# Recurrent layer with a hard-choice gate: order of the first projection, sums of the layer norm in PSUM, convolution inside the choose blocks, eight slots for the final product

**Profiler page.** The page is one execution under the profiler, slowest core; times in us unless marked ns, Lnnn a source line. Parts: engine busy times, 40 slices in busy tenths (PEclk is TensorE's granted clock), DMA queues, the critical chain, the costliest instruction groups (busy, mean ns, idle before and its releaser), DMA issues.

```text
span 2617.9 us, 28967 instructions; the slowest of 8 cores (2594.4 to 2617.9 us)
## 1 busy us (share of the span) xinstructions
PE 2408.7 (92%) x10256; PEld 1970.7 (75%) x10256; DVE 994.6 (38%) x1312; ACT 634.5 (24%) x860; POOL 664.7 (25%) x279
## 2 busy tenths in 40 slices
PE   5789959999999999999999999999999989755986
PEld 3568747888888888888888888888888868644865
DVE  5667662322221221232222223133222227831684
ACT  2443111112112112111211211211121136511650
POOL 2443232222212222222221222222222123211321
PEclk8779979999999999999999999999999999867998
DMA  8666871111111111111111101111112123354236
GB/s 228 192 217 187 199 188 48 46 40 45 41 41 57 33 49 45 45 41 41 49 41 41 57 33 49 49 41 41 41 49 73 49 85 100 102 175 129 78 100 201
DMA packets 85535, 220.14 MB, mean 84 GB/s; under 512 B 9488, under 2 KB 9616, under 8 KB 85392
## 3 DMA queue, kind: packets, MB, share of 16 engines
q1 hardware_dynamic: 71568, 193.11, 24.7%
q10 hardware_dynamic: 13824, 25.17, 3.1%
HBM read 176.30 MB, written 41.94 MB: 83 GB/s over the span
## 4 chain that ended last, share of the span: by engine, by line
PE 71%; DVE 10%; DMA 10%; issue 3%; ACT 2%; SPq 1%; POOL 1%; DVEq 0%; ACTq 0%; POOLq 0%
PE pg L489 36%; PE pg L491 35%; DMA sm<-xaD 3%; DMA w<-wall 2%; DMA outT<-sm 2%; DVE sm L935 2%; DVE sm L866 2%; DVE sm L942 1%; DMA sm<-gD 1%; DVE sm L928 1%; DVE sm L925 1%; DVE q L946 1%; POOL b L789 1%; ACT b L568 1%; DVE pg L920 1%
## 5 line engine op out<-in xcount | busy, mean ns | idle before, releaser
L489 PE MATMUL pg<-q,b 128*128 128x512 f32 x5120 | 2037.5, 398 | 148.4 <-DVE sm L956 57.8
L491 PE MATMUL pg<-q,b 128*128 128x512 f32 x5120 | 2027.8, 396 | 0.0
L489 PEld LDWEIGHTS pg<-q,b 128*128 128x128 f32 x5120 | 984.9, 192 | 374.0 <-issue 168.2
L491 PEld LDWEIGHTS pg<-q,b 128*128 128x128 f32 x5120 | 985.3, 192 | 206.7 <-issue 1.5
L789 POOL TENSOR_TENSOR b<-w,b 128x1024 fp32r<-128x1024 f32 x216 | 531.5, 2464 | 1868.2 <-ACT b L568 1868.2
L568 ACT ACTIVATE b<-w 128x1024 fp32r<-128x1024 f32 x216 | 228.3, 1057 | 922.0 <-PE pg L491 757.7
L904 DVE COPY_PREDICATED sm<-msk,pg 128x512 f32<-128x512 uint8 x224 | 165.2, 737 | 654.3 <-ACT pg L641 654.3
L888 DVE SCALAR_TENSOR_TENSOR msk<-pg,selbd,sm 128x512 uint8<-128x512 f32 x192 | 144.2, 751 | 436.3 <-PE pg L491 436.3
L641 ACT ACTIVATE pg<-pg,vecsb 128x512 f32<-128x512 f32 x224 | 148.3, 662 | 634.4 <-PE pg L491 634.4
L776 POOL TENSOR_TENSOR w<-w,w 128x1024 f32<-128x1024 f32 x56 | 134.8, 2407 | 40.2 <-DMA w<-wall 40.2
L891 DVE SCALAR_TENSOR_TENSOR sm<-pg,selbd,sm 128x512 f32<-128x512 f32 x160 | 118.7, 742 | 0.0
(11 more groups left out here) (51 smaller groups left out, 532.6 us busy)
## 6 DMA issues: line engine op xcount, KB each, us to landing
w<-wall SPq DMA_DIRECT2D x224, 512.0 KB, 3.7
sm<-xT SPq DMA_DIRECT2D x64, 256.0 KB, 6.6
sm<-xN SPq DMA_DIRECT2D x16, 512.0 KB, 6.7
xaD<-sm ACTq DMA_DIRECT2D x32, 256.0 KB, 5.7
ggD<-sm ACTq DMA_DIRECT2D x32, 256.0 KB, 4.4
pcD<-sm SPq DMA_DIRECT2D x32, 256.0 KB, 4.4
gD<-sm ACTq DMA_DIRECT2D x32, 256.0 KB, 2.5
sm<-ggD SPq DMA_DIRECT2D x32, 256.0 KB, 3.8
```

Source lines behind the costliest of these rows:

```text
L489: tensor.matmul(bank[:, :], b1[r][:, k * P:(k + 1) * P], cols(x1, k), start=(k == 0), stop=False)
L491: return tensor.matmul(bank[:, :], b2[r][:, k * P:(k + 1) * P], cols(x2, k), start=False, stop=(k == KC - 1))
```

**Old kernel.**

| | before |
|---|---|
| time, median of 3 | 2623.94 us (2618.08 to 2817.37) |
| the profiled execution | 2619.49 us, span 2617.9 us |
| cores of that execution | 2594.4 to 2617.9 us |
| PE busy | 2408.7 us, 92% of the span |
| DVE, ACT, POOL busy | 994.6, 634.5, 664.7 us |
| DMA | 220.14 MB, mean 84 GB/s |

**Task.**

```python
xn = layernorm(x)                                  # over the 1024 channels
gate, xa = split(einsum('btc,ec->bte', xn, w_in))
xc = causal_depthwise_conv4(xa) + b_conv
forget, inp = split(einsum('bte,fe->btf', xc, w_gates) + b_gates)
alpha = exp(-8 * softplus(forget_base) * sigmoid(forget))
u = sqrt(1 - alpha**2 + 1e-6) * sigmoid(inp) * xc
h_t = alpha_t * h_(t-1) + u_t                      # scan over the positions
s = einsum('bte,ce->btc', gelu(gate) * h, w_out)
logits = einsum('bsi,ki->bsk', xn, sel_w)          # 1024 outputs x 8 choices
comp = einsum('bsi,noi->bsno', xn, comp_w) + comp_b
g = silu(comp at the choice with the largest logit)
out = x + s * g
```

**Change tried.** The units of the first projection get another order, with 36 units in place of 48 for the same 64 groups. The layer norm reads x once, channels on the partitions: VectorE adds up x and x squared (squares from ScalarE) in two PSUM banks, one matmul each with a matrix of 1/1024 makes the mean and the mean square, and the second copy of x (xN) is no longer read. The scaled x stands in PSUM. VectorE does one tile of the convolution after every third unit of the choose blocks. Stage 2 uses eight banks. The recurrence takes xc from HBM in place of putting it together from its halves, keeps two of its products in PSUM, and copies the carry only where the first half ends. In the final product, the loads of g and x have eight slots each, start during the recurrence, and the stores are issued by ScalarE.

```diff
-for _tiles in ((0,), (1,), (2, 3)):
-    for _m in range(8):
-        UNITS.append(("xa", 0, _m, _tiles, _m))
-    for _m in range(8):
-        UNITS.append(("gate", 0, _m, _tiles, 8 + _m))
+for _kind, _ms, _tiles in (("xa", range(8), (0,)), ("gate", range(4), (0,)),
+                           ("gate", range(4, 8), (0, 1)), ("gate", range(4), (1, 2)),
+                           ("xa", range(8), (1, 2, 3)), ("gate", range(4, 8), (2, 3)),
+                           ("gate", range(4), (3,))):
+    for _m in _ms:
+        UNITS.append((_kind, 0, _m, _tiles, _m + (8 if _kind == "gate" else 0)))
...
+    BANK.append(_g % (4 if _u < U_SC else 8 if _u < U_W2[0] else 6))
...
 def load_g(q):                      # SyncE, before: load_out, four slots
+                if p < 4:
+                    sync.wait_ge(a_e2, 16 * (h + 1))
+                elif p < 8:
+                    sync.wait_ge(v_scan, 16 * (h + 1))
+                else:
+                    sync.wait_ge(v_o2, q - 7)
...
 def load_x(q):
+                if p < 4:
+                    sync.wait_ge(v_scan, 16 * (h + 1))
+                elif p < 8:
+                    sync.wait_ge(v_y, 16 * (h + 1))
+                else:
+                    sync.wait_ge(d_out[q % 8], 16 * (q // 8))
...
-                if 33 <= u < 49:
-                    conv_io(2 * (u - 33))
-                    conv_io(2 * (u - 33) + 1)
+                c, late = divmod(u - U_SC - 5, 3)
+                if late == 0 and 0 <= c < 32:
+                    conv_io(c)
...
 def ln_rows(t):                     # TensorE; after groups 6, 16 and 26 for tiles 1 to 3
-                tensor.wait_ge(v_dg, 8 * (t + 1))
+                tensor.wait_ge(a_sc, 2 * (t + 1))
+                tensor.matmul(S1P, meanw[:, :], S1S, start=True, stop=True).then_inc(t_ln, 1)
+                tensor.matmul(S2P, meanw[:, :], S2S, start=True, stop=True).then_inc(t_ln, 1)
...
+            def store_out(h, m):    # ScalarE
+                for tt in range(2):
+                    q = 16 * h + 2 * m + tt
+                    t = 2 * h + tt
+                    scalar.wait_ge(v_o2, q + 1)
+                    scalar.dma_start(out=rows(outT, m, t * TT, (t + 1) * TT), in_=OX(q),
+                                     ).then_inc(d_out[q % 8], 16)
...
+            def ln_sums(t):         # VectorE
+                for k in range(1, KC):
...
+                    vector.tensor_tensor(S1P, S1P, HB(c), OP.add).then_inc(v_s1, 1)
...
+                    vector.tensor_tensor(S2P, S2P, SQ(k), OP.add).then_inc(v_s2, 1)
...
-                    vector.tensor_tensor(HB(c), HB(c), pg[7][:, :],
-                                         OP.mult).then_inc(v_xs, 1)
+                    vector.tensor_tensor(XS(c), HB(c), S2P, OP.mult).then_inc(v_xs, 1)
...
 def recur(h, k, tt):
-                vector.scalar_tensor_tensor(xr, f32(cols(q1[tt], k)), S - 1.0,
-                                            f32(cols(q2[tt], k)), OP.mult,
-                                            OP.add).then_inc(v_xr, 1)
...
-                vector.tensor_tensor(SI(j), SI(j), xr, OP.mult).then_inc(v_u, 1)
+                vector.tensor_tensor(SI(j), ut, XC(r), OP.mult).then_inc(v_u, 1)
...
-            for c in range(4 * KC):
-                conv(c)
             vector.wait_ge(v_init, 8)
-            for s in range(2):
-                vector.wait_ge(d_pcs[s], 16 * 16)
             for u in range(U_SC, U_W2[0] - 1):
                 if UNITS[u][0] == "sel":
                     compare(u)
                 elif UNITS[u][2] > 0:
                     for t in range(NT):
                         choose(u, t)
+                c, late = divmod(u - U_SC - 6, 3)
+                if late == 0 and 0 <= c < 32:
+                    conv(c)
...
+                if h == 0:
+                    for k in range(KC):
+                        xc2(2, k)
                 for m in range(8):
...
                     combine(h, m, 0)
                     combine(h, m, 1)
```

More of the change, by code:

```diff
@@ L79 @@
 GBEG = [0] + GEND[:-1]
+G_SC = GBEG[U_SC]
+BANK = []
+for _g, (_u, _t) in enumerate(GROUPS):
+    BANK.append(_g % (4 if _u < U_SC else 8 if _u < U_W2[0] else 6))
+PREV = []
+for _g in range(len(GROUPS)):
+    _p = [_h for _h in range(max(0, _g - 8), _g) if BANK[_h] == BANK[_g]]
+    PREV.append(_p[-1] if _p else None)
+FIRST = {}
+for _u in range(U_SC):
+    for _t in UNITS[_u][3]:
+        FIRST.setdefault(_t, _u)
 EV = {}
@@ L85 @@
 NEV = len(EV)
-CONV = ([(0, _k) for _k in range(8)]
-        + [(1, _k) for _k in range(8)]
-        + [(_t, _k) for _k in range(8) for _t in (2, 3)])
+CONV = [(_t, _k) for _t in range(NT) for _k in range(8)]
 def build():
@@ L140, in HB, with SQ, XS @@
         def HB(c):
[L141 to L145, removed]
+            return slot(c % 16)
         def EVS(e):
             return slot(16 + e % NE)
-        DGR, DGM = w0[:, 0:TT], w0[:, TT:2 * TT]
+        def SQ(k):
+            return slot(19 + k % 2)
+        S1S, S2S = w0[:, 0:TT], w0[:, TT:2 * TT]
+        S1P, S2P = pg[4][:, :], pg[5][:, :]
+        def XS(c):
+            return pg[6 + c % 2][:, :]
         def XL(c):
-            return sm[:, 768 * (c % 2):768 * (c % 2) + 515]
+            lo = 14 * TT + 768 * (c % 2)
+            return sm[:, lo:lo + 515]
         def PC(c):
-            return slot(3 + c % 2)
+            return slot(8 + c % 2)
         def M(t):
@@ L192, in GG, with XC, OG, OX @@
             return slot(16 + r % 2)
[L194 to L198, removed]
+        def XC(r):
+            return slot(18 + r % 2)
+        def OG(q):
+            return slot(q % 8)
+        def OX(q):
+            return slot(8 + q % 8)
         d_w = [sem(f"d_w{i}") for i in range(NW)]
         d_wz, d_vec = sem("d_wz"), sem("d_vec")
-        d_xn = [sem(f"d_xn{i}") for i in range(4)]
-        d_hb = [sem(f"d_hb{i}") for i in range(12)]
+        d_hb = [sem(f"d_hb{i}") for i in range(16)]
         d_ev = [sem(f"d_ev{i}") for i in range(NE)]
@@ L302, in load_xl @@
                 if c == 0:
-                    sync.wait_ge(v_xn, 8 * NT)
+                    sync.wait_ge(v_xs, 8 * NT)
+                    for s in range(NE):
+                        sync.wait_ge(d_ev[s], 16 * ((NEV - s + NE - 1) // NE))
                 if c >= 2:
@@ L347, in load_gg, with load_xc, load_g @@
                                ).then_inc(d_gg[r % 2], 16)
-            def load_out(q):
+            def load_xc(r):
+                h, q = divmod(r, 16)
+                k, tt = divmod(q, 2)
+                t = 2 * h + tt
+                if r >= 2:
+                    sync.wait_ge(v_u, r - 1)
+                sync.dma_start(out=XC(r), in_=rows(pcD, k, t * TT, (t + 1) * TT),
+                               ).then_inc(d_xc[r % 2], 16)
+            def load_g(q):
                 h, p = divmod(q, 16)
@@ L353, in load_out, with load_x @@
                 if p < 4:
[L354 to L362, removed]
+                    sync.wait_ge(a_e2, 16 * (h + 1))
[3 more added lines that the diff above has]
+                    sync.wait_ge(v_o2, q - 7)
+                sync.dma_start(out=OG(q), in_=rows(gD, m, t * TT, (t + 1) * TT),
+                               ).then_inc(d_g[q % 8], 16)
+            def load_x(q):
                 h, p = divmod(q, 16)
@@ L378, in _, with load_gates @@
+                sync.dma_start(out=OX(q), in_=rows(xT, m, t * TT, (t + 1) * TT),
+                               ).then_inc(d_x[q % 8], 16)
+            def load_gates(r):
+                load_xc(r)
+                load_gg(r)
             sync.dma_start(out=vecs[:, :], in_=vecs_d[:, :]).then_inc(d_vec, 16)
[L379 to L382, removed]
+            for c in range(8):
                 load_hb(c)
-            load_w(1)
@@ L385, in _ @@
[L385 removed]
+            for u in range(NW):
+                load_w(u)
+            for c in range(8, 16):
                 load_hb(c)
[L387 to L389 removed]
             for u in range(NU):
                 load_w(u + NW)
[L393 to L420, removed]
[L422 to L427 removed]
@@ L429, in _ @@
+                if 5 <= u < 9:
+                    load_hb(16 + 2 * (u - 5))
+                    load_hb(17 + 2 * (u - 5))
+                if 13 <= u < 17:
+                    load_hb(24 + 2 * (u - 13))
+                    load_hb(25 + 2 * (u - 13))
+                c, late = divmod(u - U_SC - 5, 3)
+                if late == 0 and 0 <= c < 32:
+                    conv_io(c)
+                if late == 0 and 32 <= c < 34:
+                    store_pc(c - 2)
                 if u == U_W2[0] - 8:
@@ L437, in _ @@
                     sync.wait_ge(p_df, 56)
-                    for k in range(4):
+                    for k in range(3):
                         load_pc(1, k)
                 if u == U_W2[0] + 3:
-                    for k in range(4, KC):
+                    for k in range(3, KC):
                         load_pc(1, k)
-                    load_gg(0)
-                    load_gg(1)
```

(120 more changed lines are left out.)

253 lines of the change are left out of this document (96 added, 157 removed).

**Estimate beforehand.** TensorE was taken to bound the kernel; gains of 28 + 43 + 58 + 10 = 139 us were to bring it from 2619 to 2480 us, 8 times in 10 between 2435 and 2550.

**After the run.** The edit saved 5.8% of the run time.

The changed kernel takes 2474.93 us (median of 4; the lowest 2462.81) against 2625.6 us: ratio 0.942, 95% interval 0.9333 to 0.9507. In one execution of each kernel (2775.81 and 2817.37 us) half of the chip ran at a lower clock; the ratios, and the times of the experiments, leave executions of that kind out. The profiled execution is one of 2463.35 us with a span of 2461.7 us. The forecast was 2480 us, between 2435 and 2550.

The account below looks back on a forecast made before the run.

Parts of the forecast that it names:

- 28 us of a loss of 53 us: From 60 to 300 us, waiting for layer norm rows, late weights and low clock lose 53 us; 28 come back.
- fewer transfers and earlier requests: Layer norm and first projection: 12 weight blocks and xN dropped, about 69 us of transfers; rows requested after sums are ready.
- The loss of 47 us behind the first projection: From 300 to 400 us; moving the convolution between choose units hides it and regains 43 us.
- The step that blamed only VectorE: From 300 to 400 us, VectorE works off the convolution before the first comparison; 43 of 47 us recoverable.
- 58 of 89 us: From 2260 to 2430 us, four slots hold back final-product loads; eight slots loaded during the recurrence regain 58 us.
- eight halves of xc ahead of the first combination: First final product: with the recurrence's tail and some low clock, part of what stays after 58 of 89 us return.
- 10 of 39 us: From 2520 us on, the same final-product change gives 10 us, since the last recurrence and store stay.
- The way to the other side: Choose blocks: convolution tiles stall banks some 120 us and late tiles eat 28, giving 2628 us; slower by over 2%: 0.02.
- the four reasons: Lighter layer norm loading, convolution between choose units, eight early-loaded slots in the first final product, the same in the last stretch.
- the four sizes: Gains of 28, 43, 58 and 10 us, from first projection to last stretch, summing to 139 us.
- the pace of an undisturbed window: Second half's gate units: 397 matmuls in 90 us, 0.227 us each at clock 1.00; 228 us lost against it.

Follow-up runs that it names:

- a kernel with the same first projection on the same chip: Changed kernel with four slots each for the final product's loads of g and x in place of eight: 2499.23 us, ratio 0.9566; first projection 296.0 us.
- two eight-slot variants: Changed kernel with the whole convolution ahead of the choose blocks again (2544.5 us, ratio 0.9734), and with the scaled x in SBUF (2509.0 us, ratio 0.9602).

**Why the prediction was right, and where only its total was.**

The main cause of the measured gain (2625.6 to 2474.9 us, ratio 0.942) is that SyncE's list of loads no longer holds back weights and operands. SyncE issues its transfers in program order and stops at each one's wait. In the kernel before it stopped for steps of the convolution with weight loads behind them (120 us of the 160 around the end of the first projection), and in the first final product it stopped for free weight buffers (116 us of 200) with finished results and the next operands behind them. Two runs of the kernel before with one thing changed show the two parts. With the convolution moved into the choose blocks alone it lost 38 us (ratio 0.9856, interval 0.9763 to 0.9948). With one number changed, so that the final product's stores and loads stand two weight loads earlier in SyncE's order, it lost 47 us (ratio 0.9821, interval 0.9797 to 0.9845). Together that is 85 us, where the whole change brought 151 us on the first chip and 126 us on the chip of the second of these runs; whether the two gains simply add up was not tried. For the final product the order is shown to be the cause: the number moves nothing but transfers in SyncE's list. (Some loads of xc moved along; VectorE's wait for what is made of them did not fall, 6.0 us before and 8.0 after, while its wait for g fell from 89 to 24 us.) For the convolution it is argued in part: that run moves VectorE's work and SyncE's transfers together, and how its gain divides between them was only read from the waits of the trace (24.8 us of TensorE's waits for weight halves, 14.9 us for the first choose unit, which waits for the convolution's last store), not tried apart.

Point by point, with what the prediction said first:

- The layer norm and the first projection, 28 us of a loss of 53 us: 26 us came back there, and 6 us ahead of it (60 us held 116 matmuls in place of 89). The reason given, fewer transfers and earlier requests, was not tried by itself. One cause that the prediction did not name was tried: the scaled x in PSUM. With it in SBUF again the first projection took 11 us longer than a kernel with the same first projection on the same chip, 14 to 18 us longer than the changed kernel on others. The order of the units and the single pass over x share what is left, 14 to 21 us; they were not run apart.
- The loss of 47 us behind the first projection, of which 43 were claimed for the move of the convolution: 47 came back, and the move alone brought 443 matmuls into the 100 us that had held 234. The size was right. The step that blamed only VectorE, which works off the convolution before the first comparison, was part of it, as the weights behind SyncE's stops show: with the convolution put back into the changed kernel, where VectorE had been free for over 100 us ahead of the choose blocks, the first projection again took 350 us, 54 us more than in a variant on the same chip that has the convolution in the choose blocks.
- The final product of the first half, 58 of 89 us, claimed for eight slots loaded during the recurrence: 47 us came back, but the step is wrong in its cause. With four slots in the changed kernel the stage (first final product and second gates) took 218.9 us, with eight 219.6, and 221.2 and 223.1 in two eight-slot variants on the same chip as the four-slot run; with the loads started after the recurrence, 223.9; in the kernel before with only SyncE's order moved, 216.8, where it had taken 271.0. Four slots held back nothing once the stores and loads stood ahead of the weights. The part of the forecast that named what would stay, eight halves of xc ahead of the first combination, fits the trace: VectorE waits 31.2 us for them, ScalarE 47.4 us for the loads of xc that they are made from, and TensorE 26.6 us for combinations, the largest part of the 42 us left. No run tried that by itself.
- The last stretch, 10 of 39 us: mis-sized, 22 us came back. With the old final product in the changed kernel the end took 88.7 us against 76.1, so 13 us are that part's, 7 of them the early start of the loads. The rest, 8 or 9 us, is not explained by a run. The end took 96.9 us in the kernel before, but on other chips, with the same old final product, 87.3 us in the kernel before with only the convolution moved and 91.3 us with only SyncE's order changed, neither of which changes anything in the last half. This suggests that the rest is what chips differ by, but no trace of the kernel before from those chips shows it.
- The way to the other side, tiles of the convolution that hold up banks 32 times for 3.8 us: the tiles became longer than assumed, 5.8 us, and still cost TensorE nothing, also with the six banks of before.

So the total was met because the losses were read correctly from the windows and most of each was bound to go once its stop was removed. Two of the four reasons, the convolution's in part and the final product's wholly, missed that SyncE's order was the stop. That the four sizes summed to so near the measured time is partly luck: the final product was taken 11 us too high, the last stretch 12 us too low.

**What to carry to other kernels.**

When an engine starves for a load, look at what stands ahead of that load in the issuing engine's program, before adding buffers: here one number in the order of issue brought back 54 us of a stage (271.0 to 216.8), and eight slots for four brought nothing that shows (219.6 against 218.9 us). Put a store that waits for a result, and work that trails another engine, behind loads that can go now, or on another engine's list; and do not put finished work behind a load that must wait for a buffer. And a loss read as "time above the pace of an undisturbed window" tells how much there is to win, but not why; a wait's own releaser has to be followed one engine further.

**What was unexpected of the hardware.**

A VectorE operation of two operands in SBUF (the step that makes the second half of the scaled x) was stretched while GpSimd worked, and the same operation with one operand in PSUM was not: 0.68 us at the least and 2.44 us in the median (GpSimd's subtraction takes 2.39 us in the median), against 0.68 us at the least, 0.69 us at the longest. Two pairs from the kernel before (start, length), and a step that met no subtraction:

```profile
84.48 2.38 POOL L789 TENSOR_TENSOR b<-w,b 128x1024 fp32r<-128x1024 f32 x1 [5.06 <-ACT b L568]
84.96 2.45 DVE L830 SCALAR_TENSOR_TENSOR q<-q,sm 128x512 fp32r<-128x512 f32 x1 [5.11 <-ACT q L586]
105.48 2.38 POOL L789 TENSOR_TENSOR b<-w,b 128x1024 fp32r<-128x1024 f32 x1 [1.82 <-ACT b L568]
105.52 2.89 DVE L830 SCALAR_TENSOR_TENSOR q<-q,sm 128x512 fp32r<-128x512 f32 x1
109.72 0.68 DVE L830 SCALAR_TENSOR_TENSOR q<-q,sm 128x512 fp32r<-128x512 f32 x1
```

VectorE's step, though it began 0.48 us after the subtraction in one pair and 0.04 us after it in the other, ends 0.55 us after the subtraction's end in both (87.41 after 86.86, 108.41 after 107.86). The Trainium skill says that a VectorE instruction with two SBUF inputs contends with a GpSimd instruction that reads SBUF ("SBUF — State Buffer", Who interferes with whom); the trace agrees. With x in SBUF again in the changed kernel the median stayed at 0.69 us and only some of the 32 were held, up to 2.84 us, so the price depends on how the two engines happen to meet. The convolution's first step, with one tensor operand in SBUF, was held too (median 2.46 us in the choose blocks, 0.55 us before).

The granted clock of the gate units, with TensorE busy throughout, was 1.00 on the slowest core of the first chip and 0.90 and 0.88 on that of another, 371 and 363 against 398 matmuls in 90 us, in a kernel that was the same; the choose blocks took 1739 to 1740 us on both.
